# q and k projected in three tiles of 128 rows, then spread by DMA to the head pairs

**Profile.** The page is one execution under the profiler, slowest core; times in us unless marked ns, Lnnn a source line. Parts: engine busy times, 40 slices in busy tenths (PEclk is TensorE's granted clock), DMA queues, the critical chain, the costliest instruction groups (busy, mean ns, idle before and its releaser), DMA issues.

```text
span 1781.5 us, 37134 instructions
## 1 busy us (share of the span) xinstructions
PE 1725.8 (97%) x13184; PEld 1676.2 (94%) x13184; DVE 1184.5 (66%) x3062; ACT 1121.7 (63%) x3118; POOL 1052.2 (59%) x1560
## 2 busy tenths in 40 slices
PE   4799999999999999999999999999999999999986
PEld 4699999999999999999999999999999999999986
DVE  4666766676666676666667666667666667666664
ACT  3666666666666666666666666666666666666653
POOL 4856565666565666565666565666665665665553
PEclk9999999999999999999999999999999999999999
DMA  6201111101111101111101111101111101110000
GB/s 172 85 20 40 34 34 43 36 26 42 34 33 43 37 25 42 34 34 43 36 25 42 35 33 43 36 25 38 39 34 41 38 25 34 43 33 28 28 19 27
DMA packets 56007, 69.36 MB, mean 39 GB/s; under 512 B 6160, under 2 KB 55056, under 8 KB 55824
## 3 DMA queue, kind: packets, MB, share of 16 engines
q1 hardware_dynamic: 55824, 67.00, 12.6%
HBM read 54.41 MB, written 12.58 MB: 38 GB/s over the span
## 4 chain that ended last, share of the span: by engine, by line
PE 94%; POOL 1%; DVE 1%; issue 1%; ACT 1%; SPq 1%; DMA 1%; POOLq 0%; DVEq 0%; ACTq 0%
PE psum L950 25%; PE psum L952 24%; PE psum L951 24%; PE psum L1002 6%; PE psum L1019 4%; PE psum L1020 3%; PE psum L988 3%; PE psum L990 2%; PE psum L992 2%; PE psum L1043 1%; DMA xg<-in_L_gnn_b_dram 1%; POOL prob L345 0%; SPq L313 0%; DVE prob L723 0%; ACT sil L561 0%
## 5 line engine op out<-in xcount | busy, mean ns | idle before, releaser
L345 POOL TENSOR_SCALAR prob<-prob,rrec 128x256 f32<-128x256 f32 x512 | 289.3, 576 | 237.1 <-DVE rrec L730 233.0
L950 PE MATMUL psum<-x1t_h,w_h 128*128 128x256 f32 x1152 | 333.8, 290 | 4.5 <-ACT sil L561 4.5
L952 PE MATMUL psum<-x1t_h,w_l 128*128 128x256 f32 x1152 | 325.4, 282 | 0.0
L951 PE MATMUL psum<-x1t_l,w_h 128*128 128x256 f32 x1152 | 325.3, 282 | 0.0
L402 POOL TENSOR_SCALAR g_h<-sil 128x512 fp32r<-128x512 f32 x192 | 135.2, 705 | 250.9 <-DVE sil L765 237.6
L529 ACT ACTIVATE pt_h<-psum 128x512 fp32r<-128x512 f32 x256 | 153.8, 601 | 202.4 <-PE psum L1002 153.4
L950 PE MATMUL psum<-w_h,g_h 128*128 128x384 f32 x768 | 266.4, 347 | 1.6 <-DVE g_l L687 1.6
L952 PE MATMUL psum<-w_h,g_l 128*128 128x384 f32 x768 | 257.6, 335 | 0.0
L951 PE MATMUL psum<-w_l,g_h 128*128 128x384 f32 x768 | 257.3, 335 | 0.0
L522 ACT ACTIVATE prob<-prob,nmax 128x256 f32<-128x256 f32 x512 | 255.9, 508 | 0.9
L560 ACT ACTIVATE tnh<-psum,hb 128x256 f32<-128x256 f32 x384 | 182.3, 475 | 94.7 <-PE psum L952 93.8
(11 more groups left out here) (118 smaller groups left out, 5203.3 us busy)
## 6 DMA issues: line engine op xcount, KB each, us to landing
xt_raw<-in_x_t_dram SPq DMA_DIRECT2D x32, 384.0 KB, 3.2
xs<-in_x_dram SPq DMA_DIRECT2D x32, 384.0 KB, 3.1
xg<-in_x_dram SPq DMA_DIRECT2D x32, 384.0 KB, 3.1
out_dram<-x SPq DMA_DIRECT2D x32, 384.0 KB, 2.4
nadj<-in_adj_dram SPq DMA_DIRECT2D x32, 256.0 KB, 2.8
late<-in_L_gnn_w_dram SPq DMA_DIRECT2D x12, 384.0 KB, 3.4
stage<-in_L_gnn_wq_dram SPq DMA_DIRECT2D x1, 576.0 KB, 4.2
stage<-in_L_gnn_wk_dram SPq DMA_DIRECT2D x1, 576.0 KB, 6.0
```

Of the source, the lines that this page charges most:

```text
L345: last = pool.tensor_scalar(part, part, rrec[:, QT * m + q:QT * m + q + 1], 0.0, ALU.mult, ALU.add)
L950: pe.matmul(o, ah, bh, start=start, stop=False)
L951: pe.matmul(o, ah, bl, start=False, stop=False)
L952: return pe.matmul(o, al, bh, start=False, stop=stop)
```

**Timings so far.**

- time, median of 3 (lowest to highest): 1788.23 us (1787.97 to 1788.28)
- the profiled execution's own time: 1783.5 us
- its span in the profile: 1781.5 us
- granted TensorE clock, mean: 0.995
- TensorE busy: 1725.8 us, 97%
- VectorE busy: 1184.5 us, 66%
- ScalarE busy: 1121.7 us, 63%
- GpSimd busy: 1052.2 us, 59%
- DMA queue q1, share of 16 engines: 12.6%

**Reference program.**

```python
q = split_heads(x @ wq + bq)
k = split_heads(x @ wk + bk)
v = split_heads(x @ wv + bv)
scores = jnp.einsum('bhqd,bhkd->bhqk', q, k) * scaling
scores = scores + attn_bias[:, None, :, :]          # attn_bias = adj
attn = jax.nn.softmax(scores, axis=-1)
ctx = jnp.einsum('bhij,bhjd->bhid', attn, v)
ctx = ctx.transpose(0, 2, 1, 3).reshape(b, n, d)
attn_out = ctx @ wo + bo
x = _rmsnorm(x + attn_out, alpha1, gamma1)
ff = jax.nn.silu(x @ w1 + b1) @ w2 + b2
x = _rmsnorm(x + ff, alpha2, gamma2)
...
x = _layernorm(x + _L0_gnn_ref(x, adj, ...), axis=-1)
```

**Modification.** The weights of q and k keep their 384 columns as they are, and the projection is done in three tiles of 128 columns (`qk` with m = 0, 1, 2) where it was four of 112. High and low parts of q and k of a tile go to one buffer `qk_all` (128 rows by 4 by 256). SyncE then spreads the tile by DMA, within SBUF, to two buffers `qk_pair` in which a head's 48 rows begin at row 0 or at row 64: 3, 4 and 3 transfers for the three tiles, each with 4 KB a row, 512 KB a tile. `scores` waits for these transfers. The spread of tile m waits until the scores that read the buffers before are done; there is one `qk_all`, so ScalarE's copy of the next tile waits for the spread. The orders of the groups on all engines are changed around this, and the memsets of the gaps in the weights are gone.

```diff
-        wq_h, wq_l, wk_h, wk_l = [put(n, [P, KT, NPAIR * PW], F32R) for n in ("wq_h", "wq_l", "wk_h", "wk_l")]
+        wq_h, wq_l, wk_h, wk_l = [put(n, [P, KT, D], F32R) for n in ("wq_h", "wq_l", "wk_h", "wk_l")]
...
-        qh, ql, kh, kl = [[put(f"{n}{m}", [P, TB], F32R) for m in range(2)] for n in ("qh", "ql", "kh", "kl")]
+
+        qk_all = put("qk_all", [P, 4, TB], F32R)
+        qk_pair = [put(f"qk_pair{n}", [P, 4, TB], F32R) for n in range(2)]
+        QH, QL, KH, KL = range(4)
...
+        def pieces(m):
+            found = []
+            for hd in range(H):
+                lo, hi = max(hd * DH, m * P), min((hd + 1) * DH, (m + 1) * P)
+                if lo < hi:
+                    found.append((hd // 2, hd % 2, lo - hd * DH, lo - m * P, hi - lo))
+            return found
+
+        def arrived(m, b):
+            return 16 * len(pieces(m)) * (b + 1)
...
                 if nx:
                     load_xt(i + 1, 1 - o)
                     load_adj(i + 1, 1 - o)
...
+                if c0:
+                    spread_qk(i, 1)
...
                 if c2:
                     load_xg(i - 2)
+                if c0:
+                    spread_qk(i, 2)
...
                 if c3:
                     store(i - 3, 1 - o)
...
                 if c0:
                     load_xs(i)
+                if nx:
+                    spread_qk(i + 1, 0)
+
+            def spread_qk(b, m):
+
+                sp.wait_ge(proj_l, copies(b, f"qk{m}"))
+                since(sp, sc_done, H * b + 2 * m)
+                for p, a, to, at_, n in pieces(m):
+                    sp.dma_start(qk_pair[p % 2][64 * a + to:64 * a + to + n, :, :].bitcast(F32), qk_all[at_:at_ + n, :, :].bitcast(F32))\
+                        .then_inc(qk_in[m], 16)
...
-            def qk(b, p, o, after):
+            def qk(b, m, o, after):
...
-                cols = slice(p * PW, (p + 1) * PW)
+                cols = slice(m * P, (m + 1) * P)
                 for which, (wh, wl) in enumerate(((wq_h, wq_l), (wk_h, wk_l))):
...
-                        last = three(psum[0:PW, PROJ_BANK, which * TB:(which + 1) * TB], wh[:, k, cols], wl[:, k, cols],
+                        last = three(psum[:, PROJ_BANK, which * TB:(which + 1) * TB], wh[:, k, cols], wl[:, k, cols],
...
             def scores(b, p):
 
-                pe.wait_ge(proj_l, copies(b, f"qk{p}"))
+                if p < KT:
+                    pe.wait_ge(qk_in[p], arrived(p, b))
                 since(pe, max_done, 4 * (NPAIR * b + p))
                 lower, upper = slice(0, DH), slice(64, 64 + DH)
-                qhi, qlo, khi, klo = qh[p % 2], ql[p % 2], kh[p % 2], kl[p % 2]
+                qhi, qlo, khi, klo = [qk_pair[p % 2][:, n, :] for n in (QH, QL, KH, KL)]
...
                 if c1:
                     out_proj(i - 1, 1, 1 - o, (t1_done, NT * (i - 1) + 1))
+                if c0:
+                    transposes(i, 1, 1)
+                    scores(i, 3)
                 if c2:
                     ff2(i - 2, 2)
                 if c0:
-                    transposes(i, 1, 1)
-                    qk(i, 3, o, (t1_done, NT * (i - 1) + 2) if c1 else (proj_l, copies(i, 'qk2')))
...
                 if nx:
-                    qk(i + 1, 0, 1 - o, (x1t_lo, KT * (i - 1) + 2) if c1 else (proj_l, copies(i, 'qk3')))
+                    qk(i + 1, 0, 1 - o, (x1t_lo, KT * (i - 1) + 2) if c1 else (proj_l, copies(i, 'qk2')))
                 if c2:
                     ff2(i - 2, 5)
```

More of the change, by code:

```diff
@@ L70, in resnorm_kernel @@
         sw, nmean, sv, msv, rstd = [put(n, [P, NT]) for n in ("sw", "nmean", "sv", "msv", "rstd")]
-        junk1, junk2, junk3 = [put(n, [P, D], BF16) for n in ("junk1", "junk2", "junk3")]
+        junk1, junk2 = [put(n, [P, D], BF16) for n in ("junk1", "junk2")]
         xt_h, xt_l, xt_raw = [], [], []
@@ L116, in resnorm_kernel @@
         const_in = sem("const_in")
+        qk_in = [sem(f"qk_in{m}") for m in range(KT)]
         xt_in, adj_in, x_in, xg_in, out_dma = [sem(n) for n in ("xt_in", "adj_in", "x_in", "xg_in", "out_dma")]
@@ L153, in first @@
         def first(b):
-            return isinstance(b, int) and b == 0
-        def at(i, n):
-            return isinstance(i, int) and i == n
+            return b == 0
         chunks = [("wq", 0), ("wk", 0), ("wv", 0)] + [("wo", n) for n in range(WO_CHUNKS)] \
@@ L180, in chunk_parts @@
             s = stage_of(c)
[L181 to L191, removed]
+            if name in ("wq", "wk", "wv"):
+                h, l = {"wq": (wq_h, wq_l), "wk": (wk_h, wk_l), "wv": (wv_h, wv_l)}[name]
+                return [(s[:, 0:KT * D].rearrange("p (k n) -> p k n", k=KT), h[:, :, :], l[:, :, :])]
             if name == "wo":
@@ L280, in work @@
                     load_adj(i + 1, 1 - o)
+                if first(i):
+                    for c in range(EARLY, EARLY + 5):
+                        load_chunk(c)
+                if c0:
+                    spread_qk(i, 1)
+                if first(i):
+                    load_chunk(EARLY + 5)
+                    load_chunk(EARLY + 6)
+                if i == 1:
+                    for c in range(EARLY + 8, NCHUNK - 1):
+                        load_chunk(c)
                 if c2:
                     load_xg(i - 2)
+                if c0:
+                    spread_qk(i, 2)
+                if first(i):
+                    load_chunk(EARLY + 7)
+                if i == 1:
+                    load_chunk(NCHUNK - 1)
                 if c3:
                     store(i - 3, 1 - o)
[L285 to L290, removed]
                 if c0:
                     load_xs(i)
[L294 to L298, removed]
+                if nx:
[6 more added lines that the diff above has]
+                        .then_inc(qk_in[m], 16)
             load_chunk(0)
@@ L302, in _ @@
             load_chunk(1)
-            sp.wait_ge(zero_done, 1)
-            for n in range(2):
-                load_pair_bias(n, qk_bias_in)
+            for tile, dram in ((nbq, bq), (bkc, bk)):
+                sp.dma_start(tile[:, :], dram.rearrange("(m p) -> p m", p=P), allow_slow_non_contiguous=True)\
+                    .then_inc(qk_bias_in, 16)
             load_chunk(2)
             load_adj(0, 0)
-            load_pair_bias(2, const_in)
+            sp.wait_ge(zero_done, 1)
+            for a in range(2):
+                sp.dma_start(bvc[64 * a:64 * a + DH, :], bv.rearrange("(r a d) -> a d r", r=NPAIR, a=2)[a],
+                             allow_slow_non_contiguous=True).then_inc(const_in, 16)
             sp.dma_start(g1c[:, :], gamma1.rearrange("(k p) -> p k", p=P), allow_slow_non_contiguous=True).then_inc(const_in, 16)
@@ L404, in work @@
             def work(i, o, nx, c0, c1, c2, c3):
+                if c3:
+                    norm2_root(i - 3)
+                if c2:
+                    hidden_high(i - 2, 0)
                 if c0:
                     normalise(i, 0, 0)
+                if c1:
+                    ctx_high(i - 1, 2, 1 - o)
+                if c2:
+                    hidden_high(i - 2, 1)
                 if c3:
                     layer_mean(i - 3)
-                if c2:
-                    hidden_high(i - 2, 0)
-                    hidden_high(i - 2, 1)
+                    layer_root(i - 3)
                 if c0:
                     normalise(i, 0, 1)
[L414 to L417, removed]
+                if first(i):
+                    split_weights(EARLY + 1)
+                if i == 1:
+                    split_weights(EARLY + 9)
                 if c1:
+                    ctx_low(i - 1, 2, 1 - o)
                     ctx_high(i - 1, 3, 1 - o)
-                if c3:
-                    layer_root(i - 3)
-                if c1:
                     ctx_low(i - 1, 3, 1 - o)
@@ L434, in work @@
                     normalise(i, 1, 1)
[L435 to L438, removed]
+                if first(i):
+                    split_weights(EARLY + 3)
+                if i == 1:
+                    split_weights(EARLY + 11)
+                if c0:
+                    normalise(i, 2, 0)
                 if c1:
                     norm1_root(i - 1, 0)
-                if c0:
-                    ctx_high(i, 0, o)
-                if c1:
                     norm1_root(i - 1, 1)
@@ L447, in work @@
                 if c0:
-                    normalise(i, 2, 0)
-                if c0:
+                    ctx_high(i, 0, o)
                     normalise(i, 2, 1)
[L451 to L454, removed]
+                if first(i):
+                    split_weights(EARLY + 5)
+                if i == 1:
+                    split_weights(EARLY + 13)
                 if c2:
                     hidden_high(i - 2, 5)
+                    add_xg(i - 2)
+                if c0:
+                    normalise(i, 3, 0)
+                    add_bo(i)
                 if c1:
                     add_b2(i - 1, 0, 1 - o)
+                if c0:
+                    ctx_high(i, 1, o)
```

(239 more changed lines are left out.)

75 lines of the change are left out of this document (20 added, 55 removed).

**Forecast.** TensorE, busy 97% of the span, was taken to bound the kernel. From 1788.2 us, 64.6 us of matmuls went off and 6 us came on (5 collisions, 2 start, less 1 memsets): about 1730 us, range 1719 to 1752.

**Outcome.** The kernel now needs 2.3% less time.

| | before | after |
|---|---|---|
| time, median (lowest to highest) | 1788.1 us (1787.1 to 1788.28) | 1746.18 us (1745.15 to 1746.84) |
| span of the profiled execution | 1781.5 us | 1744.9 us |
| granted TensorE clock, mean | 0.995 | 0.983 |

The ratio is 0.9766, 95% interval 0.9749 to 0.9783: 41.9 us less, where the forecast was 58 us less. The profiled execution of before took 1783.5 us, 4.6 us less than the median, so the two spans differ by 36.6 us only; differences within the traces add up to that, and the losses read from them come out some 5 us too large.

What follows compares the result with a forecast made beforehand.

Steps and rivals of the forecast that it cites:

- What the change gains: TensorE's q and k projections: 54 matmuls a block for 72, 2.02 us less a block, 64.6 us over 32 blocks.
- The path through the spread: Tile 0, projection to scores: copies and landing need 5.7 us, other groups cover about 7.8 us, some 2 us to spare.
- The 5 us that the forecast allowed for collisions in steady steps: TensorE's waits where a load collides with a spread: 0.1 to 0.2 us a block, 5 us in all.
- the allowance for the start: Start of the kernel: first scores wait for a spread with nothing else to do, 2 us added.
- The landing time: Spread of one tile: 384 KB land in 3.1 to 3.2 us, so 512 KB should take about 4.2 us.
- The single buffer for the tiles: The single `qk_all` may hold spreads back; with SyncE's queue as alternative, TensorE waits over 2.5 us a block, 80 us in all.
- What was feared most: SyncE's single ordered queue or `qk_all` delays spreads: TensorE waits over 2.5 us a block, 1804 us; slower given 0.04.

**Why the prediction was right on the sign and 16 us off.**

The kernel was forecast at 1730 us (1719 to 1752), from 1788 us, and took 1746.2 us: 42 us less in place of 58. The main cause of the gain was forecast rightly; the cost of the first steps was not, and the range was wide enough to hold it.

**What the change gains was sized right.** It was said that 54 projection matmuls of q and k a block in place of 72 save 2.02 us a block, 64.6 us in all, from start distances of 0.118 and 0.120 us in the trace. The steady step went from 53.55 to 51.52 us, 2.03 us less, and with 18 matmuls a block put back into the changed kernel it went to 53.70 us. This is the main cause of the measured gain: TensorE is busy without a gap in steady steps, before and after (60.00 of 60 us from 600 to 660 us), so each matmul taken from its queue leaves the time at its start distance, and that was 0.118 us with 112 columns of weights and 0.120 us with 128. The kernel with the matmuls put back took 64.7 us more, 1810.9 us; that this is nearly the 64.6 us of the forecast is in part luck, since the matmuls put back are wider (2.18 us a steady step) and the first four blocks took them up at 3.9 us.

**The path through the spread was sized nearly right for steady steps.** It was estimated at 5.7 us from the end of a tile's projection to its scores, with 7.8 us of other groups ahead of them. In one steady step tile 0's projection ended at 632.8 us, its last transfer was issued at 635.8 us and landed within 3.7 us, and the scores began at 640.5 us without a wait: some 6.7 us used of 7.7, so 1 us to spare where 2 were forecast. It held: from 200 to 1600 us TensorE waited for a transfer once, for 0.3 us. The 5 us that the forecast allowed for collisions in steady steps were not needed: without any transfer the steady step took 51.49 us, with 512 KB a tile moved 51.52 us.

**The step that failed is the allowance for the start.** The sum had 2 us for it, on the ground that the first scores wait for a spread with nothing else to do. They cost some 23 us: 32 steps at 2.03 us are 65.0 us, and 41.9 us came. The 5 us not needed in steady steps offset part of that miss, which leaves the 16 us between forecast and result. Of the 23 us the spread is 16.2 us: without transfers the kernel took 1730.0 us. Four things were missed:

- The trace of before showed that TensorE has too little queued in the first two steps to cover anything (84.8 of 120 us busy), since the output projection and the feed-forward layer of earlier blocks, which cover the spread later, don't exist yet. Each of the three spreads of block 0 was therefore waited for (10.8 us in the first 60 us), not one, and more waits followed (15.5 us in the whole execution).
- The landing time, 4.2 us for a tile, was scaled from the medians of the 384 KB loads, 3.1 to 3.2 us, and the first spreads meet the loads of the start. The transfers of tile 0 took 6.1 us each in the median, and 8.2 us passed from the first one's issue to the scores; those of tile 1 took 6.4 us, against 3.0 us in a steady step. With only the spread of tile 1 put ahead of the weight loads its transfers landed in 2.9 us and the kernel took 1740.5 us, 5.7 us less. By the Trainium skill, DMA: Bandwidth & Descriptors, section Queues, rings and completion order, each DMA engine takes its descriptors in the order of the ring; the swap agrees with that, 6.4 against 2.9 us behind and ahead of the loads.
- The single buffer for the tiles was named as a danger for steady steps only. In block 0 ScalarE's copy of tile 1 began 4.0 us after its projection had ended, as it had to wait for the spread of tile 0, so late landings add up. No run had a second buffer, so what it would give back isn't known.
- Some 6 to 7 us of the missing 23 remain without the spread. The forecast had no term for new orders of the groups and of the start loads in the first steps. That they cost it is argued, not shown: no run had the old orders with the new tiles.

**The clock looks like a sign more than a cause.** In the first steps of the changed kernel, where TensorE waits, the granted clock fell from 2.4 to 1.2 GHz, for 51 us in place of 10 us in the profiled execution of before. (That execution had a mean clock of 0.995 and fourteen others of the same kernel 0.988 to 0.994, so the usual difference is smaller.) With matmuls without use put into those waits it was at 1.2 GHz for 14 us, and the kernel took 1742.4 us, 3.8 us less. Without the spread, the same trick gave nothing that can be measured (ratio to before 0.9666 against 0.9677, the intervals overlap). The Trainium skill, TensorE: Matmul & The Clock Gate, section Terms, prices throttled time at half its length for half speed; by that 37.6 us less would have brought 18.8 us as an estimate. It brought 3.8 us here, net of the fillers' own time, and the measurement decides. That half speed costs little where the engine spends the slow stretch waiting is the likely reading; how much of the difference is the fillers' own cost no run shows.

**What was feared most didn't happen.** It was that SyncE's ordered queue or the single tile buffer `qk_all` holds spreads back, so that TensorE waits 2.5 us a block, 1804 us in all. It waited for transfers 15.5 us in the whole execution, nearly all of it in the first steps, where both of these causes show.

**What to carry to other kernels.**

In a pipelined kernel that TensorE fills, a matmul with 112 columns of weights costs what one with 128 does (0.118 and 0.120 us here); fill all 128 columns and let DMA engines with room put the rows where they are needed, as long as the pipeline has other groups to put ahead of the reader. Size steady steps and the first steps apart: a new wait that was covered in some 28 steps here cost 16 us in the first four, where the pipeline wasn't filled, at landing times of 6 us in place of 3. Put a small transfer that somebody waits for ahead of the bulk loads of the start in the same queue.

**What the hardware showed beside this.**

VectorE is busier after than before, 1204.5 against 1184.5 us, though it has 72 instructions fewer. The operation that writes `g_l` went from 764 to 1101 ns in the mean. Timelines of VectorE and then GpSimd around one of the long ones in the kernel after (start us, us):

```profile
608.64 0.50 DVE L811 TENSOR_SCALAR x<-x,nmean,rstd 128x384 f32<-128x384 f32 x1
609.05 2.34 DVE L707 TENSOR_TENSOR g_l<-sil,g_h 128x512 fp32r<-128x512 f32 x1
611.32 0.15 DVE L750 RECIPROCAL rrec<-rsum 128x2 f32<-128x2 f32 x1
```

```profile
607.49 0.62 POOL L425 TENSOR_SCALAR g_h<-sil 128x512 fp32r<-128x512 f32 x1
608.08 0.84 POOL L345 TENSOR_SCALAR xt_h<-xt_raw 128x768 fp32r<-128x768 f32 x1
609.00 1.84 POOL L347 TENSOR_TENSOR xt_l<-xt_raw,xt_h 128x768 fp32r<-128x768 f32 x1
```

VectorE's operation with two operands in SBUF started 0.05 us after one of GpSimd's and ended 0.55 us after that one's end at 610.84 us, where its median is 0.69 us: it looks as if it stood still in between. The Trainium skill, SBUF — State Buffer, section SBUF: two separate sides, says that the two engines share a pair of ports which the one that starts first holds for the whole instruction; these rows agree. The two meet about once a step: 29 of the 192 operations that write `g_l` took over 1.5 us, and none did before. Before, the same number of long ones fell on another operation with two operands in SBUF, the multiplication of `x` by `a_bc` (mean 1373 ns, now 921 ns), each begun 0.12 us after GpSimd's product of `xg` and `g_bc` and 2.27 us long; so the new order moved the meeting more than it made one. It cost nothing that shows: TensorE waited 0.3 us from 200 to 1600 us.

A transfer costs SyncE some 0.6 us to issue (0.51 to 0.68 us for the ten of the spread in a steady step), so the four transfers of tile 1 occupy it for 2.4 us, not much less than the 3.0 us in which one lands.
